# One ring of four key slots, twelve probability slots, signals by halves and another order of steps in a two-layer audio tower

**Profiler page.** One profiled execution on the slowest core, in us unless ns is written; L12 is line 12 of the kernel. 1 busy time (PEld: TensorE's weight loads), 2 busy tenths in 40 slices (PEclk: granted clock), 3 DMA queues, 4 the chain that ended last, 5 costly groups with the idle time before them and its releaser, 6 DMA issues.

```text
span 261.3 us, 6383 instructions; the slowest of 8 cores (259.0 to 261.3 us)
## 1 busy us (share of the span) xinstructions
PE 242.0 (93%) x2368; PEld 183.0 (70%) x2368; DVE 217.7 (83%) x644; ACT 191.6 (73%) x326; POOL 60.9 (23%) x123
## 2 busy tenths in 40 slices
...
DMA packets 10485, 14.97 MB, mean 57 GB/s; under 512 B 1255, under 2 KB 8278, under 8 KB 10454
## 3 DMA queue, kind: packets, MB, share of 16 engines
...
HBM read 10.71 MB, written 3.84 MB: 56 GB/s over the span
## 4 chain that ended last, share of the span: by engine, by line
PE 38%; DVE 16%; ACT 3%; issue 3%; POOL 1%; DVEq 0%; ACTq 0%
PE st L946 7%; PE bank L926 6%; PE acc L970 6%; DVE bank L1557 4%; PE bank L1018 3%; PE bank L844 3%; PE bank L1029 3%; ACT parts L1180 1%; PE bank L1037 1%; PE bank L1144 1%; DVE qr L1636 1%; DVE columns L1560 1%; PE bank L981 1%; PE bank L834 1%; PE bank L1154 1%
## 5 line engine op out<-in xcount | busy, mean ns | idle before, releaser
L1223 ACT ACTIVATE probs<-st 125x500 f32<-125x500 f32 x168 | 93.5, 593 | 23.0 <-PE st L946 21.2
L1557 DVE CUSTOM_DVE_ANT_0 bank<-bank,causal 125x500 f32<-125x500 f32 (+1 forms) x128 | 76.5, 630 | 4.9 <-PE bank L926 4.7
L926 PE MATMUL bank<-kp,qp 96*125 96x250 bf16 (+1 forms) x384 | 64.4, 262 | 1.7 <-DMA qp<-spread 1.2
L946 PE MATMUL st<-qp,kp 108*125 108x250 bf16 (+1 forms) x404 | 62.1, 258 | 0.0
L1402 POOL TENSOR_SCALAR_AFFINE_SELECT probs<-probs 125x500 f32<-125x500 f32 x48 | 31.4, 657 | 108.7 <-ACT probs L1223 108.7
L926 PEld LDWEIGHTS bank<-kp,qp 96*125 96x125 bf16 x384 | 43.7, 136 | 12.2 <-issue 5.0
L946 PEld LDWEIGHTS st<-qp,kp 108*125 108x125 bf16 x404 | 40.0, 136 | 9.2 <-issue 3.2
L970 PE MATMUL acc<-probs,va 125*17 125x250 f32 (+1 forms) x808 | 42.9, 341 | 0.2
L1180 ACT ACTIVATE qp<-bank 12x1000 bf16<-12x1000 bf16 (+1 forms) x32 | 31.6, 997 | 4.2 <-PE bank L1154 2.5
L1560 DVE TENSOR_REDUCE mx<-bank 125x1 f32<-125x250 f32 x64 | 26.3, 411 | 3.6 <-PE bank L926 3.2
L970 PEld LDWEIGHTS acc<-probs,va 125*17 125x17 f32 x808 | 19.3, 97 | 13.1 <-issue 3.7
...
## 6 DMA issues: line engine op xcount, KB each, us to landing
...
w_o<-in_wo SPq DMA_DIRECT2D x2, 256.0 KB, 9.4
...
```

The source lines that it names most:

```text
L926: last = mm(o[0:TB, j * n + k:j * n + k + w], qp[0:KROWS, q_slot(layer, p), h0 + j, i % BP * TB:(i % BP + 1) * TB], kp[layer][0:KROWS, (k0 ...
L946: last = mm(st[n % SBANKS][0:TB, j * nq:(j + 1) * nq], kp[layer][:, kb // BP, h, kb % BP * TB:(kb % BP + 1) * TB], qp[:, q_slot(layer, p), ...
L1223: nc.scalar.activation(probs[:, chunk % RING, half * 500:(half + 1) * 500], st[n % SBANKS][0:TB, 0:500], ACT.Exp, scale=scale).then_inc(s_ ...
L1557: ins = v.tensor_tensor_reduce(o[0:TB, 0:n], o[0:TB, 0:n], causal[:, SPLIT * TB - n:SPLIT * TB], 1.0, NEG, ALU.add, ALU.max, to)
```

**Timings so far.**

| | before |
|---|---|
| median of three runs, us | 266.41 (262.01 to 279.65) |
| profiled execution, us | 263.11 |
| span of its slowest core, us | 261.3 |
| TensorE products, busy us (share) | 242.0 (93%) |
| TensorE weight loads, busy us | 183.0 (70%) |
| VectorE, busy us | 217.7 (83%) |
| ScalarE, busy us | 191.6 (73%) |
| GpSimd, busy us | 60.9 (23%) |
| granted TensorE clock of the eight cores | 0.983 to 0.989 |
| HBM read, written, MB | 10.71, 3.84 |

**Computes.**

```python
def _layernorm(x, axis=-1, eps=1e-05):
    m = jnp.mean(x, axis=axis, keepdims=True)
    v = jnp.var(x, axis=axis, keepdims=True)
    return (x - m) / jnp.sqrt(v + eps)
...
    # x is 8 x 128 x 750 f32: 750 tokens of width 256 in each sample, 16 heads of 16
    h = _L0_tok_ref(x, L0_tok_W, L0_tok_b)          # mean of a forward and a backward EWMA, then a 128 x 256 product
    h = h + _L0_attn_ref(_layernorm(h, axis=-1), L0_attn_Wqvk, L0_attn_Wo)
    h = h + _L0_ffn_ref(_layernorm(h, axis=-1), L0_ffn_Wg, L0_ffn_ln_scale, L0_ffn_ln_bias, L0_ffn_W1, L0_ffn_b1, L0_ffn_W2, L0_ffn_b2)
    h = h + _L1_attn_ref(_layernorm(h, axis=-1), L1_attn_Wqkv, L1_attn_Wo)
    h = h + _L1_ffn_ref(_layernorm(h, axis=-1), L1_ffn_rhs)
    return h
...
    # the core of both attentions: causal softmax over 750 keys (layer 1 turns q and k by position first)
    scores = jnp.einsum('bhqd,bhkd->bhqk', q, k) / math.sqrt(DH)
    scores = jnp.where(causal, scores, -jnp.inf)
    attn = jax.nn.softmax(scores, axis=-1)
    out = jnp.einsum('bhqk,bhkd->bhqd', attn, v)
...
    # _L0_ffn_ref: the token goes to the one of 8 experts (256-64-256, gelu) with the largest gate
    # _L1_ffn_ref: rows quantized to int8 by their largest magnitude, times a quantized 256 x 256 matrix
```

**Patch.** The keys of both layers share four slots in place of three slots each; part 1 and part 2 of layer 1 take the slots of layer 0's parts 0 and 1, and wait for layer 0's last scores. `probs` has 12 slots in place of 8. Fourteen products with zeros at the start become eleven, and the operand that they read is cleared first. The stages that split queries and keys of part 0 (high, rest, mid, low, copies) signal after each half (queries, then keys) and not after both; the scaling of the experts' first weights is cut in four. The order of the steps on all five engines is rewritten, and so are the banks that they use; no step is added or dropped.

```diff
-IDLE_PRODUCTS = 14
+IDLE_PRODUCTS = 11
...
-RING = 8
+RING = 12
...
+KEY_SLOTS = 4
...
+def k_slot(layer, p):
+    return (layer * NP + p) % KEY_SLOTS
...
-        kp = [sb(f"kp{n}", [SROWS, NP, H, TP], BF16) for n in range(2)]
+        kp = sb("kp", [SROWS, KEY_SLOTS, H, TP], BF16)
...
                 sp.wait_ge(s_spread[layer][w][p][piece], 16)
+                if w == 1 and layer * NP + p >= KEY_SLOTS:
+                    sp.wait_ge(s_scores, SCORES[last_scores(1, 1)] + 1)
...
     "PE": """
-bias0@3 tok:0@1 tok:1@3 tok:2@1 xt:0:0@3 qk0:0@3 qk0:1@2 xt:0:1@3 v:0:0@4 xt:0:2@0 qk:0:0:1@1 qk:0:1:1@2
-pack:0:0@0 pack:1:0@4 pack:0:1@3 pack:1:1@2 pack:0:2@0 pack:1:2@2 max:0:0:0@1 max:0:0:1@4 max:0:0:2@0 qk:0:0:2@3
...
+bias0@1 tok:0@0 tok:1@3 tok:2@2 xt:0:0@0 qk0:0@0 qk0:1@1 xt:0:1@3 xt:0:2@0 v:0:0@4 qk:0:0:1@3 qk:0:1:1@2
+pack:0:0@4 pack:1:0@1 pack:0:1@0 pack:1:1@2 pack:0:2@3 qk:0:0:2@4 max:0:0:0@2 pack:1:2@3 max:0:0:1@0 max:0:0:2@1
...
-scan bias0 scanrest tok:0 stats:0:0 tok:1 apply:0:0 stats:0:1 tok:2 stats:0:2 apply:0:2 qk0:0 qk0:1 low0:0
...
+scan scanrest bias0 tok:0 stats:0:0 tok:1 apply:0:0 stats:0:1 tok:2 stats:0:2 apply:0:2 qk0:0 qk0:1 low0:0
...
-strips:1:1:2:0 store:0 storelast:4 store:1 storelast:5
+strips:1:0:2:0 strips:1:1:2:0 store:0 store:1 storelast:4 storelast:5
...
                 act.wait_ge(s_own, 3)
-                own = own_head[KROWS:SROWS].unsqueeze(1).unsqueeze(3).broadcast_to([SHIFT_ROWS, NP * NG, GH, TP // 2])
-                for layer in range(2):
-                    rows = kp[layer][KROWS:SROWS].rearrange("p a h t -> p (a h t)").bitcast(F32)
-                    copy(rows.rearrange("p (a h t) -> p a h t", a=NP * NG, h=GH), own).then_inc(s_ones[layer], 1)
+                own = own_head[KROWS:SROWS].unsqueeze(1).unsqueeze(3).broadcast_to([SHIFT_ROWS, 2 * NG, GH, TP // 2])
+                for slots in (slice(0, 2), slice(2, 4)):
+                    rows = kp[KROWS:SROWS, slots].rearrange("p a h t -> p (a h t)").bitcast(F32)
+                    copy(rows.rearrange("p (a h t) -> p a h t", a=2 * NG, h=GH), own).then_inc(s_ones, 1)
...
-                copy(grown[:, 0, t, :, :, 4:6], r[:, 0].broadcast_to([TB, H, DH, 2]))
+                copy(grown[:, 0, t, :, :, 4:6], r[:, 0].broadcast_to([TB, H, DH, 2])).then_inc(s_mid0, 1)
                 copy(grown[:, 1, t, :, :, 1:6:4], r[:, 1].broadcast_to([TB, H, DH, 2])).then_inc(s_mid0, 1)
...
             def low0(s, t):
-                dve.wait_ge(s_mid0, t + 1)
+                dve.wait_ge(s_mid0, 2 * t + 1)
                 r = rest0[t].rearrange("p w (h d) -> p w h d", h=H)
                 v.tensor_tensor(grown[:, 0, t, :, :, 3], r[:, 0], grown[:, 0, t, :, :, 5], ALU.subtract)
+                dve.wait_ge(s_mid0, 2 * t + 2)
                 v.tensor_tensor(grown[:, 1, t, :, :, 0], r[:, 1], grown[:, 1, t, :, :, 5], ALU.subtract).then_inc(s_low0, 1)
```

More of the change, by code:

```diff
@@ L341 @@
[L341 to L399, removed]
-scores:1:2:0:2:0 max:1:5:14@4 max:1:5:15@2 max:1:6:0@1 scores:1:2:0:3:0 max:1:6:1@3 scores:1:2:0:3:1 max:1:6:2@0
@@ L416 @@
-values:1:2:3:9 values:1:2:3:10 turnlast:5@1 wofirst:5@4 ffn:1@2 aolast:5@0 wolast:5@0 qtlast:4@2 ffnlast:4@0
-qtlast:5@3 ffnlast:5@0
+bias0@1 tok:0@0 tok:1@3 tok:2@2 xt:0:0@0 qk0:0@0 qk0:1@1 xt:0:1@3 xt:0:2@0 v:0:0@4 qk:0:0:1@3 qk:0:1:1@2
+pack:0:0@4 pack:1:0@1 pack:0:1@0 pack:1:1@2 pack:0:2@3 qk:0:0:2@4 max:0:0:0@2 pack:1:2@3 max:0:0:1@0 max:0:0:2@1
+max:0:0:3@2 qk:0:1:2@3 max:0:0:4@4 max:0:0:5@1 pack:0:3@0 pack:1:3@2 shiftpe:0:0:0@0 max:0:1:0@4 max:0:1:1@1
+max:0:1:2@2 v:0:1@0 scores:0:0:0:0:0 max:0:1:3@4 max:0:1:4@3 max:0:1:5@1 shiftpe:0:0:1@2 v:0:2@0
@@ new lines @@
+scores:0:0:0:0:1 scores:0:0:0:1:0 v:0:3@3 scores:0:0:1:0:0 shiftpe:0:1:0@2 max:0:2:0@4 max:0:2:1@0 max:0:2:2@1
+values:0:0:0:0 values:0:0:0:1 max:0:2:3@2 max:0:2:4@4 max:0:2:5@0 scores:0:0:1:0:1 max:0:2:6@1 max:0:2:7@3
+scores:0:0:1:1:0 v:0:4@2 max:0:2:8@4 scores:0:0:2:0:0 scores:0:0:2:0:1 max:0:2:9@1 max:0:2:10@0 shiftpe:0:1:1@3
+max:0:2:11@4 max:0:2:12@2 values:0:0:1:0 values:0:0:1:1 scores:0:0:2:1:0 max:0:2:13@3 max:0:2:14@1 max:0:2:15@4
+scores:0:0:3:0:0 scores:0:0:3:0:1 values:0:0:2:0 values:0:0:2:1 max:0:3:0@3 scores:0:0:3:1:0 max:0:3:1@1
@@ new lines @@
+turn:0:0:0@4 shiftpe:0:2:0@2 v:0:5@0 max:0:3:2@1 max:0:3:3@3 scores:0:1:0:0:0 max:0:3:4@2 scores:0:1:0:0:1
+max:0:3:5@1 max:0:3:6@0 shiftpe:0:2:1@4 max:0:3:7@3 values:0:0:3:0 values:0:0:3:1 scores:0:1:0:1:0 max:0:3:8@1
+scores:0:1:0:1:1 max:0:3:9@0 max:0:3:10@3 scores:0:1:0:2:0 max:0:3:11@4 scores:0:1:0:3:0 max:0:3:12@1
+max:0:3:13@2 max:0:3:14@0 scores:0:1:0:3:1 max:0:3:15@3 scores:0:1:1:0:0 values:0:1:0:0 scores:0:1:1:0:1
+scores:0:1:1:1:0 values:0:1:0:1 scores:0:1:1:1:1 max:0:4:0@2 max:0:4:1@4 scores:0:1:1:2:0 turn:0:0:1@1
@@ new lines @@
+max:0:4:2@3 shiftpe:0:3:0@0 scores:0:1:1:3:0 values:0:1:0:2 values:0:1:0:3 bias1@2 max:0:4:3@0 max:0:4:4@1
+scores:0:1:1:3:1 max:0:4:5@4 scores:0:1:2:0:0 max:0:4:6@3 max:0:4:7@2 scores:0:1:2:0:1 max:0:4:8@0 max:0:4:9@1
+scores:0:1:2:1:0 ao:0:0@4 scores:0:1:2:1:1 max:0:4:10@2 shiftpe:0:3:1@3 scores:0:1:2:2:0 max:0:4:11@0
+max:0:4:12@1 scores:0:1:2:3:0 values:0:1:1:0 values:0:1:1:1 values:0:1:1:2 values:0:1:1:3 scores:0:1:2:3:1
+max:0:4:13@0 max:0:4:14@1 max:0:4:15@4 scores:0:1:3:0:0 wo:0:0@2 max:0:5:0@1 scores:0:1:3:0:1 max:0:5:1@0
@@ new lines @@
+wo:0:1@3 scores:0:1:3:1:0 scores:0:1:3:1:1 max:0:5:2@4 shift:0:4@1 max:0:5:3@2 values:0:1:2:0 values:0:1:2:1
+values:0:1:2:2 values:0:1:2:3 max:0:5:4@1 scores:0:1:3:2:0 max:0:5:5@3 scores:0:1:3:3:0 max:0:5:6@4 max:0:5:7@2
+turn:0:1:0@0 max:0:5:8@1 max:0:5:9@3 scores:0:1:3:3:1 values:0:1:3:0 values:0:1:3:1 values:0:1:3:2
+values:0:1:3:3 scores:0:2:0:0:0 max:0:5:10@2 max:0:5:11@0 scores:0:2:0:0:1 max:0:5:12@1 xt:1:0@3 max:0:5:13@4
+scores:0:2:0:1:0 max:0:5:14@2 scores:0:2:0:1:1 turn:0:1:1@0 max:0:5:15@3 scores:0:2:0:2:0 max:0:6:0@2
@@ new lines @@
+max:0:6:1@4 scores:0:2:0:3:0 ao:0:1@1 scores:0:2:0:3:1 logit:0@3 scores:0:2:0:4:0 max:0:6:2@1 shift:0:5@2
+scores:0:2:0:4:1 wo:0:2@0 scores:0:2:0:5:0 scores:0:2:0:5:1 max:0:6:3@3 wo:0:3@4 max:0:6:4@2 scores:0:2:1:0:0
+mask:0@3 max:0:6:5@0 max:0:6:6@1 max:0:6:7@4 scores:0:2:1:0:1 max:0:6:8@2 scores:0:2:1:1:0 values:0:2:0:0
+values:0:2:0:1 values:0:2:0:2 values:0:2:0:3 values:0:2:0:4 scores:0:2:1:1:1 max:0:6:9@4 max:0:6:10@0
+scores:0:2:1:2:0 xt:1:1@3 scores:0:2:1:3:0 max:0:6:11@2 scores:0:2:1:3:1 max:0:6:12@4 max:0:6:13@1 max:0:6:14@0
@@ new lines @@
+scores:0:2:1:4:0 values:0:2:0:5 max:0:6:15@4 scores:0:2:1:4:1 max:0:7:0@2 scores:0:2:1:5:0 max:0:7:1@1 logit:1@3
+scores:0:2:1:5:1 shift:0:6@0 values:0:2:1:0 values:0:2:1:1 values:0:2:1:2 values:0:2:1:3 values:0:2:1:4
+values:0:2:1:5 scores:0:2:2:0:0 max:0:7:2@4 scores:0:2:2:0:1 w1:0:0@2 max:0:7:3@0 w1:0:1@1 max:0:7:4@0
+max:0:7:5@4 max:0:7:6@3 scores:0:2:2:1:0 scores:0:2:2:1:1 max:0:7:7@0 max:0:7:8@2 w2:0@1 max:0:7:9@0 mask:1@4
+scores:0:2:2:2:0 scores:0:2:2:3:0 w2:1@3 scores:0:2:2:3:1 scores:0:2:2:4:0 max:0:7:10@1 max:0:7:11@4 w1:1:0@3
@@ new lines @@
+w1:1:1@2 xt:3:0@1 max:0:7:12@4 max:0:7:13@3 max:0:7:14@0 scores:0:2:2:4:1 max:0:7:15@2 scores:0:2:2:5:0
+qktok:0@1 scores:0:2:2:5:1 shift:0:7@0 qktok:1@4 scores:0:2:3:0:0 scores:0:2:3:0:1 turn:0:2:0@1 scores:0:2:3:1:0
+w2:2@3 scores:0:2:3:1:1 scores:0:2:3:2:0 values:0:2:2:0 values:0:2:2:1 values:0:2:2:2 values:0:2:2:3
+values:0:2:2:4 values:0:2:2:5 scores:0:2:3:3:0 scores:0:2:3:3:1 w2:3@0 scores:0:2:3:4:0 scores:0:2:3:4:1
+pack1:0:0:0@3 pack1:1:0:0@4 scores:0:2:3:5:0 scores:0:2:3:5:1 values:0:2:3:0 values:0:2:3:1 values:0:2:3:2
@@ new lines @@
+values:0:2:3:3 values:0:2:3:4 values:0:2:3:5 v:1:0@4 turn:0:2:1@0 pack1:0:0:1@2 max:1:0:0@3 ao:0:2@1
+pack1:1:0:1@0 xt:3:1@4 wo:0:4@1 wo:0:5@0 qktok:2@1 qktok:3@2 pack1:0:1:0@3 pack1:1:1:0@1 xt:1:2@0 pack1:0:1:1@3
+logit:2@4 qk:1:0:1@1 qk:1:1:1@2 pack1:1:1:1@0 v:1:1@3 mask:2@4 max:1:0:1@1 max:1:0:2@2 w1:2:0@4 max:1:0:3@1
+w1:2:1@3 max:1:0:4@4 max:1:0:5@2 max:1:1:0@0 w2:4@2 shiftpe:1:0:0@4 w2:5@0 max:1:1:1@4 v:1:2@2 shiftpe:1:0:1@1
+max:1:1:2@3 max:1:1:3@2 v:1:3@0 max:1:1:4@3 max:1:1:5@4 scores:1:0:0:0:0 xt:3:2@2 scores:1:0:0:0:1 max:1:2:0@1
@@ new lines @@
+max:1:2:1@0 max:1:2:2@3 max:1:2:3@4 qktok:4@2 max:1:2:4@1 shiftpe:1:1:0@0 qktok:5@3 shiftpe:1:1:1@2 max:1:2:5@4
+max:1:2:6@0 scores:1:0:0:1:0 scores:1:0:1:0:0 v:1:4@1 scores:1:0:1:0:1 max:1:2:7@3 scores:1:0:1:1:0
+values:1:0:0:0 values:1:0:0:1 max:1:2:8@1 qk:1:0:2@4 max:1:2:9@2 max:1:2:10@0 scores:1:0:2:0:0 scores:1:0:2:0:1
+qk:1:1:2@3 max:1:2:11@4 max:1:2:12@2 max:1:2:13@1 values:1:0:1:0 values:1:0:1:1 scores:1:0:2:1:0 max:1:2:14@0
+scores:1:0:3:0:0 max:1:2:15@2 v:1:5@3 scores:1:0:3:0:1 values:1:0:2:0 values:1:0:2:1 turn:1:0:0@4 max:1:3:0@2
@@ new lines @@
+shiftpe:1:2:0@1 scores:1:0:3:1:0 max:1:3:1@3 max:1:3:2@0 max:1:3:3@2 max:1:3:4@1 scores:1:1:0:0:0
+scores:1:1:0:0:1 max:1:3:5@0 max:1:3:6@3 max:1:3:7@2 scores:1:1:0:1:0 scores:1:1:0:1:1 shiftpe:1:2:1@1
+max:1:3:8@0 scores:1:1:0:2:0 max:1:3:9@3 values:1:0:3:0 values:1:0:3:1 scores:1:1:0:3:0 max:1:3:10@1
```

(22 more changed lines are left out.)

208 lines of the change are left out of this document (101 added, 107 removed).

**Outcome.** Run time went up by 1.1%.

The change makes the kernel slower: the ratio to the kernel before is 1.0114, with a 95% interval of 1.0081 to 1.0146, about 3 us. The median of 25 runs is 268.57 us (264.05 to 291.94), against 263.46 us before (262.01 to 279.65, 26 runs). Both medians include executions in which a die got a lower TensorE clock (8 of the 51), while the ratios leave these out and also every execution over 1.5% above its kernel's fastest, which drops seven more of the changed kernel (268.3 to 270.5 us); with the seven kept its median is 267.7 us against 263.4 before, a loss of 4 us.

What follows compares the result with a forecast made beforehand. TensorE's instruction stream was taken to bound the kernel nearly everywhere. From about 262.5 us, 1.5 us for the start and splitting stages and 1 us for the new order, 2.5 us less, gave 260.0 us, range 256.0 to 264.5.

Steps and rivals of the forecast that it cites:

- 2.5 us of gain: Whole kernel: 1.5 us from the start and splitting stages plus 1 us from later values products, taken off 262.5 us.
- level of 262.5 us: The starting time of the sum, about that of the profiled execution and the fastest run of the kernel before.
- Within 2%: Whole kernel: the time changes by no more than 2% either way; chance 0.80.
- Only the two ends leave TensorE idle: TensorE idles 3.0 us of the first 20 and 10.2 us of the last 22, and is busy nearly everywhere else.
- the earlier end of the zero products: At the start, eleven zero products in place of fourteen end about 1.3 us earlier, of which 0.5 us is usable.
- A signal after the first half: Splitting of part 0: removes VectorE's 0.54 us wait for a ScalarE pair; about as much in layer 1's same stages.
- All terms of the start: Fewer zero products and earlier signals in the splitting of part 0 and of layer 1: 1.5 us together.
- The shorter copy into the keys: Keys in four slots shorten a copy that ends before ScalarE is needed; worth nothing.
- the ring of twelve slots: Lets ScalarE run further ahead of values products; little by itself, as exponentials wait 21.2 of 23.0 us for scores.
- small waits hidden in TensorE's busy time: Twelve slots allow an order with values products later, which closes these waits; put at 1 us of gain.
- The strongest way to the other side: New order delays maxima or scores where TensorE and VectorE are nearly full: 265 us; slower by over 2% had chance 0.06.

**Why the prediction was wrong.**

The main cause of the slower kernel is the new order of steps, not the slots, the signals or the zero products. With the old order and all the rest of the change the kernel takes 0.9935 of the time before (0.9881 to 0.9990); with the new order as well it takes 1.0114 (1.0081 to 1.0146). The order costs about 4.7 us (3 to 6 by the two intervals), and the rest of the change gives back 1.7.

Inside the order, most of the time is lost in waits of TensorE for the strips of queries and keys that are written to DRAM and read back. In the profiled execution five of eight cores end 2 to 4 us behind the others, at 262.7 to 264.6 us against 260.5 to 260.9, and the slowest core has 3.7 us of waits for key strips where the kernel before has 1.2 us for query strips. One step of it is shown by itself: with the loads of the experts' weights (1.8 MB) moved ahead of part 2's strips, as the new order has them, and nothing else changed, the kernel before takes 1.0215 of its time (1.0150 to 1.0280), with a wait of 3.3 to 5.4 us for query strips on every core. With those loads moved back in the changed kernel the ratio is 1.0056 (1.0009 to 1.0103).

What remains there is not traced to one step. The waits near 41 us and near 170 us stay, on other cores in each execution. Near 41 us the timelines show two differences: the slowest key strip takes up to 6.0 us to land in place of 4.4, and TensorE is ready for the strips in a median of 6.7 us from the issue of the first, in place of 7.7. Moving the splitting of part 2's pieces back, on top of the late loads, did not help (1.0188), and moving it forward in the old order cost at most little (0.9966, 0.9932 to 1.0001). That the strips of layer 1 come late where a packet of instructions falls into the write of the pieces is a correlation over 80 cores; 24 extra instructions did not shift that packet clear of the write, so it was not tested.

A smaller part of the loss is no wait for strips. From the first exponential to the end, cores that never wait for a strip take 221.3 and 221.4 us in the kernel before and 222.4 and 222.5 in the changed kernel with late loads. Where that 1 us goes was not traced.

Point by point:

- The forecast was 260.0 us, within 256.0 to 264.5. The median is 268.57 us, above the range, and even the lowest of 25 runs, 264.05, is above the forecast by 4 us. The sum was 2.5 us of gain from a level of 262.5 us; the level measured 263.46, and the kernel lost 3 by the ratio. "Within 2%", the likeliest of the three cases, came true by that ratio, on the side that was not forecast.
- Only the two ends leave TensorE idle, the prediction said. This was read from three stretches, the first 20 us and the last 42. In between, TensorE waited 1.2 us for query strips near 65 us on that core and 0.7 us for normalised rows near 96 us on every core.
- Of the earlier end of the zero products only 0.5 us could be used. This held as far as it can be seen. The first exponential starts at 37.5 us in the median core against 38.1, which is this term and the next together.
- A signal after the first half was to remove a wait of 0.54 us in the splitting of part 0, and the same stages of layer 1 were to give as much. The first half held: that VectorE step has no idle time before it any more. The second did not: from the first product of layer 1's queries and keys to the 100th exponential it takes 69.1 us before and 68.9 without the new order. All terms of the start were put at 1.5 us together, and all of the change but the order measured 0.65%, or 1.7 us, with an interval of 0.3 to 3.1. That they agree is partly luck: 0.7 us of the gain is the wait near 96 us, which is gone on all eight cores and stood in no term.
- The shorter copy into the keys was to give nothing, and the ring of twelve slots by itself little. Nothing speaks against it, and nothing shows it: neither was run alone, and the slots and the scaling of the experts' weights in four pieces are both open as what ended the wait near 96 us.
- The new order was to close small waits hidden in TensorE's busy time, for 1 us. This is the step that failed, by sign and by size: 1 us of gain was put where 4.7 us were lost, and even cores without a wait for strips became 1 us slower from the first exponential on. The 1 us was a guess about TensorE, VectorE and ScalarE alone. The order of SyncE, which stood in the diff with the loads moved past two sets of strips, was given no term, though the kernel before already had TensorE waiting for query strips.
- The strongest way to the other side was told as delayed maxima and scores, at 265 us. The time was nearer to what came; the mechanism was in the main another, since it is transfers that come late, and on some of the eight cores only.
